# Graph attention layer on one core: record stores and row copies issued by GpSimd, small columns turned by TensorE, the diagonal and the layer weights loaded later, four projections placed beside the first sort

## The chip, the cores and the metric

The kernel runs on one core of a Trainium2 chip. The metric is the device time of one execution in microseconds, the median of several runs. Engines are named as the profile names them: PE (TensorE matmuls) and PEld (its weight loads), DVE (VectorE), ACT (ScalarE), POOL (GpSimd), SP (SyncE, which here only issues DMAs). The core has 16 DMA engines, which serve a queue of SP's (hardware_dynamic in the profile) and a queue of POOL's (software_dynamic).

## The reference

One layer of graph attention over 4096 nodes with 256 features, 8 heads of 32, and an adjacency matrix of int32 (some four neighbours a row beside the diagonal):

```python
mask = adj + eye(n)
q, k, v = (h @ W.T + b for each), reshaped to (n, 8, 32)
scores = einsum('nhd,mhd->hnm', q, k) / sqrt(32)
scores = where(mask == 0, -1e9, scores)
ctx = einsum('hnm,mhd->nhd', softmax(scores), v).reshape(n, 256)
h1 = layer_norm(h + ctx @ Wo.T + bo, ln1_g, ln1_b)
ff = relu(h1 @ W1.T + b1) @ W2.T + b2          # W1 is 1024 x 256
h2 = layer_norm(h1 + ff, ln2_g, ln2_b)
```

x is 4096 x 256 float32 (4.2 MB), adj is 4096 x 4096 int32 (67 MB). The kernel reads the whole of adj once, lists each row's neighbours, sorts rows by how many they have, and attends only to listed neighbours.

## The kernel before, in words

A tile is 128 rows; there are T = 32 of them. The work has these parts:

**Projections.** `project(j)` on PE multiplies tile j of x (transposed, `xT_sb`, loaded by SP) with the weights: two 128x512 matmuls for k and v and two of 128x256 for q. Each appears in the trace as four matmul records of line 1116 and four of line 1118. `take_projection(j)` on DVE (lines 770 and 772) adds the biases and writes one record of 3 x 256 words a row into one of JB = 6 buffers. `rec_store(j)` sends it to the scratch `rec_dram` (384 KB), and `x_copy` copies rows of x into the same records from memory to memory, so that one gather later brings x, q, k and v of a row. A buffer is used again only when its store of six tiles earlier has landed (`rec_out`).

**Listing.** Each tile of adj comes in two halves of 1 MB (`half_in`, 3 buffers). ACT squares each to bf16 (`cast`, line 590, 5 buffers). DVE clears the diagonal block (line 779). PE multiplies with powers of two and so packs 16 flags into one word (`pack`, line 1134 and 1138). DVE takes the largest words of two tiles and unpacks neighbour numbers (`list_rows`, lines 785 to 824).

**Sorts.** The 32 tiles form three groups of 10, 10 and 12 (TG = 10). When a group is listed, its rows are ranked by degree: `class_rows`, `spread_totals`, `rank_rows`, `turns`, `take_lists` on DVE (lines 832 to 881), `count_classes`, `place_rows`, `turn_lists` on PE (lines 1149 to 1167). After `take_lists(0)` the semaphore rec_made lets POOL gather.

**Steps.** A loop of 47 steps, written into each engine's own order: step n gathers (POOL, lines 531 and 535; GB = 6 gathers in flight, and a ring of 42 slots that holds the rows), scores (DVE, line 938 on), weighs (ACT, 605), sums values (DVE, 955 to 966), projects the context (PE, 1190 to 1198), and for pairs of tiles runs the norms and the two feed-forward matmuls (1218 and 1231). Casts, packs and lists of the remaining 40 halves run between, four casts a step at first.

Before the loop stand 10 steps `a` of the first group: PE does `project` for the tiles of JSTEP[a] and then packs two halves. JSTEP shares all 32 projections over these ten steps, three or four each. All orders are written out by hand; no scheduler moves anything. SP issues in this order, and each instruction waits for what it needs with all later ones behind it: a half, the row copy, the stores of the step before (which wait for DVE), a half, the next xT tiles (which wait for PE). After them come all remaining weights, the vectors, four small columns, three halves, the diagonal's 4096 words, and the other halves. ACT waits for all constants (`consts_in`) before the loop, as PE and DVE do.

A second path (`dense`) stands at the end and runs only when a flag says that some row has too many neighbours. `flag_bad_rows` in step 20 needs the diagonal (`diag_in`).

## Time and profile before

| what | value |
|---|---|
| median of 3 runs | 680.5 us (680.41 to 680.86) |
| the profiled execution | 682.82 us |
| its span in the trace | 681.0 us |
| PE busy | 514.9 us (76%) |
| DVE busy | 480.3 us (71%) |
| POOL busy | 333.0 us (49%) |
| ACT busy | 319.8 us (47%) |
| mean of DMA over the span | 217 GB/s, 147.76 MB |

The profiled execution is one run of the program with the profiler on; its span begins and ends with the first and the last instruction, and 1.8 us lie around it. No engine is busy for the whole span, and the stages have different limits, so the shares above decide nothing by themselves. The span falls into the first group's ten steps (to 124 us), its sort (to 143 us), the steps that still load adj (to some 362 us), and those that don't.

### The profile page before, as it was taken

How to read it: one execution, taken by the hardware profiler on the slowest of the kernel's cores; microseconds unless marked ns; L12 is line 12 of the kernel's file. 1: busy time of each engine (PE TensorE's matmuls, PEld its weight loads, DVE VectorE, ACT ScalarE, POOL GpSimd, SP SyncE). 2: the span in 40 equal slices, each digit the busy share in tenths (PEclk: the TensorE clock that was granted, in tenths of full speed). 3: DMA queues.
4: the chain of work that ended last, by engine and by line, in shares of the span. 5: the costliest groups of instructions: out<-in, count | busy, mean ns of one | idle time of the engine just before them, and what ended most of it. 6: DMA issues, size and time to landing. Idle time of an engine off the chain costs nothing.

```text
span 681.0 us, 8271 instructions
## 1 busy us (share of the span) xinstructions
PE 514.9 (76%) x2353; PEld 392.7 (58%) x2353; DVE 480.3 (71%) x1149; ACT 319.8 (47%) x673; POOL 333.0 (49%) x342
## 2 busy tenths in 40 slices
PE   2899999353455467878598797998999577999990
PEld 1565565242333355657486576776877455777880
DVE  7454666745878898898977999799855799960121
ACT  1534244236364254656474343564554534555641
POOL 6100000047650446885377087888888888621113
PEclk9899999787777687878798798998999788999995
DMA  8999999999999566778375034546553344300001
GB/s 232 355 406 404 372 404 401 371 318 418 409 418 378 226 224 266 265 235 288 143 270 163 9 117 115 155 128 180 153 166 97 108 144 125 94 23 16 17 16 48
DMA packets 55968, 147.76 MB, mean 217 GB/s; under 512 B 14781, under 2 KB 29885, under 8 KB 47729
## 3 DMA queue, kind: packets, MB, share of 16 engines
q1 hardware_dynamic: 36016, 92.05, 36.1%
q0 software_dynamic: 19904, 55.16, 25.3%
q8 instruction: 21, 0.34, 0.2%
q14 instruction: 27, 0.21, 0.1%
HBM read 141.32 MB, written 20.97 MB: 238 GB/s over the span
## 4 chain that ended last, share of the span: by engine, by line
DVE 44%; PE 38%; issue 7%; POOL 4%; DMA 2%; ACT 2%; POOLq 1%; DVEq 0%; ACTq 0%
PE bank L1231 9%; PE bank L1134 7%; PE bank L1218 6%; PE bank L1116 6%; DVE ring L958 6%; DVE score L939 5%; DVE ring L938 5%; DVE ring L962 4%; POOL ring L535 3%; PE bank L1118 3%; DMA ring<-rec_scratch,rec 2%; DVE words_left L788 2%; DVE ring L763 2%; PE bank L1198 2%; DVE words L792 2%
## 5 line engine op out<-in xcount | busy, mean ns | idle before, releaser
L535 POOL DMA_INDIRECT ring<-rec_scratch,rec x172 | 221.3, 1287 | 52.4 <-issue 52.4
L590 ACT ACTIVATE adj_b_sb<-adj_i_sb 128x2048 bf16<-128x2048 int32 x64 | 121.8, 1905 | 112.6 <-DMA adj_i_sb<-in_adj 98.3
L1218 PE MATMUL bank<-h1T,w_sb 128*128 128x256 f32 x512 | 123.8, 394 | 9.6 <-ACT uT L664 9.6
L1231 PE MATMUL bank<-w_sb,uT 128*128 128x256 f32 x512 | 126.0, 402 | 3.2 <-ACT uT L664 3.1
L531 POOL DMA_INDIRECT ring<-rec_scratch,rec x32 | 42.2, 1320 | 156.8 <-issue 145.2
L1218 PEld LDWEIGHTS bank<-h1T,w_sb 128*128 128x128 f32 x512 | 99.4, 199 | 27.3 <-issue 13.8
L1231 PEld LDWEIGHTS bank<-w_sb,uT 128*128 128x128 f32 x512 | 101.4, 203 | 20.1 <-ACT uT L664 5.5
L1134 PE MATMUL bank<-adj_b_sb,bit_diag 128*128 128x256 bf16 x512 | 80.3, 322 | 14.1 <-DVE adj_b_sb L779 14.1
L664 ACT ACTIVATE uT<-bank,b_sb 128x256 f32<-128x256 f32 x128 | 58.0, 474 | 69.1 <-PE bank L1218 69.1
L1134 PEld LDWEIGHTS bank<-adj_b_sb,bit_diag 128*128 128x128 bf16 x512 | 59.1, 116 | 31.5 <-issue 13.4
L1116 PE MATMUL bank<-early,ring 128*128 128x512 f32 x128 | 63.0, 616 | 18.0 <-DMA early<-in_bv 12.4
L1190 PE MATMUL bank<-ident,ctx 128*128 128x128 f32 x64 | 15.1, 323 | 72.1 <-DVE ctx L966 72.0
L938 DVE TENSOR_TENSOR ring<-ring 128x1280 f32<-128x1280 f32 (+6 forms) x32 | 59.3, 1852 | 9.4 <-DMA ring<-rec_scratch,rec 9.4
L958 DVE TENSOR_TENSOR ring<-ring,weight 128x1280 f32<-128x1280 f32 (+6 forms) x32 | 59.5, 1860 | 1.1
L939 DVE TENSOR_REDUCE score<-ring 128x40 f32<-128x1280 f32 (+6 forms) x32 | 59.3, 1853 | 1.1
L551 POOL DMA_INDIRECT out_h<-y_sb,rec x32 | 37.8, 1182 | 44.4 <-DVE shift L992 33.9
L545 POOL TENSOR_TENSOR rstd<-var,neg_half 128x4 f32<-128x4 f32 (+1 forms) x19 | 18.1, 955 | 80.8 <-DVE var L984 80.6
L1190 PEld LDWEIGHTS bank<-ident,ctx 128*128 128x128 f32 x64 | 7.9, 154 | 78.3 <-DVE ctx L966 77.6
L962 DVE TENSOR_TENSOR ring<-ring 128x512 f32<-128x512 f32 (+4 forms) x60 | 46.8, 781 | 2.1
L627 ACT ACTIVATE y_sb<-bank 128x256 f32<-128x256 f32 x32 | 12.2, 382 | 74.4 <-PE bank L1234 74.4
L1116 PEld LDWEIGHTS bank<-early,ring 128*128 128x128 f32 x128 | 23.7, 195 | 36.7 <-issue 23.4
L611 ACT ACTIVATE attT<-bank 128x256 f32<-128x256 f32 x32 | 12.1, 379 | 63.8 <-PE bank L1190 63.8
(135 smaller groups left out, 703.5 us busy)
## 6 DMA issues: line engine op xcount, KB each, us to landing
adj_i_sb<-in_adj SPq DMA_DIRECT2D x64, 1024.0 KB, 8.6
rec_scratch<-y_sb SPq DMA_DIRECT2D x12, 384.0 KB, 9.2
ring<-in_xT SPq DMA_DIRECT2D x32, 128.0 KB, 7.8
rec_scratch<-uT SPq DMA_DIRECT2D x10, 384.0 KB, 9.7
rec_scratch<-ring SPq DMA_DIRECT2D x10, 384.0 KB, 9.7
ring<-rec_scratch,rec POOLq DMA_INDIRECT x204, 4.7
rec_scratch<-in_x SPq DMA_DIRECT2D x8, 384.0 KB, 9.0
rec_scratch<-in_x SPq DMA_DIRECT2D x2, 512.0 KB, 10.9
```

The source lines that it names most:

```text
L531: pool.indirect_dma_start(ring[:, u:u + 2, :].rearrange("p u n -> p (u n)"), None, rec_dram, bass.IndirectOffsetOnAxis(rec[:, s, S:S + 1], 0),
L535: pool.indirect_dma_start(ring[:, u + 2 + i, :], None, kv_rows, bass.IndirectOffsetOnAxis(rec[:, s, i:i + 1], 0), bounds_check=2 * N - 1, ...
L590: nc.scalar.activation(adj_b_sb[:, i % BB, :], adj_i_sb[:, i % AB, :], ACT.Square, accum_out=row_sum[:, t, half:half + 1]).then_inc(adj_ca ...
L664: nc.scalar.activation(uT[:, f, :], ff1_ps_at(u, f), ACT.Relu, bias=b1_sb[:, f:f + 1])\
L938: link(nc.vector.tensor_tensor(keys, keys, ring[:, u, D:2 * D].unsqueeze(1).to_broadcast([P, c + 1, D]), ALU.mult))
L939: link(nc.vector.tensor_reduce(score[:, 0:c + 1, :], keys.rearrange("p c (h d) -> p c h d", h=H), AX.X, ALU.add))
L958: link(nc.vector.tensor_tensor(by_head, by_head, w.unsqueeze(3).to_broadcast([P, c + 1, H, DK]), ALU.mult))
L962: link(nc.vector.tensor_tensor(values[:, 0:half, :], values[:, 0:half, :], values[:, left - half:left, :], ALU.add))
L1116: nc.tensor.matmul(bank[j % 2][:, :], rows[:, k, :], wkv_sb[:, k, :], start=k == 0, stop=k == KD - 1)
L1134: ins = nc.tensor.matmul(words_ps(t), bit_diag[:, a, :], adj_b_sb[:, i % BB, c * B:(c + 1) * B], start=half == 0 and c == 0, stop=False)
L1218: ins = nc.tensor.matmul(ff1_ps_at(u, f), w1_sb[:, k, f * P:(f + 1) * P], h1T[:, k, :], start=k == 0, stop=k == KD - 1)
L1231: nc.tensor.matmul(ff2_bank(u, i)[:, 0:D], uT[:, f, i * P:(i + 1) * P], w2_sb[:, f, :], start=f == 0, stop=False)
```

## The change

The record stores and row copies move from SP's program to POOL's. JSTEP gives 28 projections to the ten steps and keeps the last four (LEFT = 4) in an eleventh entry: tiles 28 and 29 are projected before `count_classes(0)`, tiles 30 and 31 between `place_rows(0)` and `turn_lists(0)`. DVE takes them at matching places. The first sort uses banks 6 and 7 of PSUM for its results, since banks 0 to 3 now hold projections at that time. The four small vectors b1, ln1_g, ln1_b and b2 are loaded by POOL as 14 rows of 128 words into `h1T`, turned to columns by one PE transpose, and copied to `cols` by DVE. SP issues w1, w2 and the last two vectors among the halves from 27 on and the diagonal behind the last half. The waits for `consts_in` go from ACT and DVE; PE waits at the projection of the context and, for `layers_in`, at the first feed-forward matmul.

```diff
+    LEFT = 4
+    JSTEP = [range((T - LEFT) * a // TG, (T - LEFT) * (a + 1) // TG) for a in range(TG)] + [range(T - LEFT, T)]
...
+        cols = sb("cols", [P, KF + 3 * KD])
+        col_rows = h1T[0:KF + 3 * KD, 0, 0:P]
...
-        CONSTS_IN = 3 * 16 + 3 * 16 + 4 * 16
+        CONSTS_IN = 2 * 16
+        LAYERS_IN = 2 * 16 + 2 * 16
...
-            at, to = ((3, 1), (3, 1), (5, 5))[g]
+            at, to = ((6, 7), (3, 1), (5, 5))[g]
...
@@ sync: x_copy, rec_store and columns_in are gone @@
             for a in range(TG):
                 half_in(2 * a + 3)
-                x_copy(JSTEP[a])
-                if a >= 1:
-                    for j in JSTEP[a - 1]:
-                        rec_store(j)
                 half_in(2 * a + 4)
                 for j in JSTEP[a]:
                     xT_load(j + XB)
             half_in(2 * TG + 3)
-            for j in JSTEP[TG - 1]:
-                rec_store(j)
-            weights_in(consts_in, (wo_sb[:, :, :], woT), (w1_sb[:, :, :], w1T), (w2_sb[:, :, :], w2T))
-
-            for i in range(2 * TG + 4, 2 * (TG + AHEAD)):
+            weights_in(consts_in, (wo_sb[:, :, :], woT))
+            for i in range(2 * TG + 4, 2 * (TG + AHEAD) + AB):
                 half_in(i)
-            vectors_in(consts_in, (g2_sb[:, :], ln2_g), (be2_sb[:, :], ln2_b))
-            columns_in(consts_in, (b1_sb[:, :], b1), (g1_sb[:, :], ln1_g), (be1_sb[:, :], ln1_b), (b2_col[:, :], b2))
-            for i in range(2 * (TG + AHEAD), 2 * (TG + AHEAD) + AB):
+            weights_in(layers_in, (w1_sb[:, :, :], w1T))
+            half_in(2 * (TG + AHEAD) + AB)
+            weights_in(layers_in, (w2_sb[:, :, :], w2T))
+            vectors_in(layers_in, (g2_sb[:, :], ln2_g), (be2_sb[:, :], ln2_b))
+            for i in range(2 * (TG + AHEAD) + AB + 1, 2 * T):
                 half_in(i)
...             the diagonal's DMA now stands behind this loop
@@ gpsimd @@
+            for dst, v in ((0, b1), (KF, ln1_g), (KF + KD, ln1_b), (KF + 2 * KD, b2)):
+                pool.dma_start(h1T[dst:dst + v.shape[0] // P, 0, 0:P], v.rearrange("(k p) -> k p", p=P)).then_inc(col_rows_in, 16)
+            for rows in JSTEP:
+                x_copy(rows)
+                for j in rows:
+                    rec_store(j)
...
-            pool.wait_ge(x_out, TG * 16)
+            pool.wait_ge(x_out, len(JSTEP) * 16)
@@ scalar @@
-            act.wait_ge(consts_in, CONSTS_IN)
@@ vector @@
             spread_totals(0)
+            for j in JSTEP[TG][0:2]:
+                take_projection(j)
             rank_rows(0)
             turns(0)
+            for j in JSTEP[TG][2:]:
+                take_projection(j)
             take_lists(0)
...
-            dve.wait_ge(consts_in, CONSTS_IN)
+            dve.wait_ge(cols_ps, 1)
+            link(nc.vector.tensor_copy(cols[:, :], bank[2][:, 0:KF + 3 * KD]))
@@ tensor @@
+            for j in JSTEP[TG][0:2]:
+                project(j)
             count_classes(0)
             place_rows(0)
+            for j in JSTEP[TG][2:]:
+                project(j)
             turn_lists(0)
+            pe.wait_ge(col_rows_in, 4 * 16)
+            pe.wait_ge(q_taken, T)
+            nc.tensor.transpose(bank[2][:, 0:KF + 3 * KD], col_rows, ident[0:KF + 3 * KD, 0:KF + 3 * KD]).then_inc(cols_ps, 1)
             for i in range(2 * TG, 2 * (TG + AHEAD)):
                 pack(i)
-            pe.wait_ge(consts_in, CONSTS_IN)
...
             def ff1(u, f):
+                pe.wait_ge(layers_in, LAYERS_IN)
```

PE around the first sort, before: the last step's projections and packs, then the counting, placing and turning.

```order
L1118 MATMUL bank<-early,ring 128x256 x2
L1134 MATMUL bank<-adj_b_sb,bit_diag 128x256 x16
L1138 MATMUL bank<-word_no,bit_diag 128x256
L1149 MATMUL bank<-ones_bf,in_class 128x1
L1149 MATMUL bank<-ones_bf,in_class 32x1
L1156 MATMUL bank<-in_class,earlier 128x160
L1158 MATMUL bank<-earlier,total 128x160 x2
L1167 MATMUL bank<-ring 128x180 x10
```

The same place after, from tile 29's projection on (the rows of tile 28 ahead of it read alike; lines are some numbers higher):

```order
L1121 MATMUL bank<-early,ring 128x512 x2
L1123 MATMUL bank<-early,ring 128x256 x2
L1151 MATMUL bank<-ones_bf,in_class 128x1
L1151 MATMUL bank<-ones_bf,in_class 32x1
L1158 MATMUL bank<-in_class,earlier 128x160
L1160 MATMUL bank<-earlier,total 128x160 x2
L1121 MATMUL bank<-early,ring 128x512 x2
L1123 MATMUL bank<-early,ring 128x256 x2
L1121 MATMUL bank<-early,ring 128x512 x2
L1123 MATMUL bank<-early,ring 128x256 x2
L1169 MATMUL bank<-ring 128x180 x10
```

Two projections now stand ahead of the counting, and two more between placing and turning. DVE at the same sort, before, from the totals to the ranks:

```order
L840 COPY rec_list<-row_no 128x10
L841 COPY rec_list<-deg 128x10
L846 CAST total<-bank 128x128
L846 CAST total<-bank 32x128
L854 TENSOR_TENSOR placed<-in_class,bank 128x160
L855 TENSOR_REDUCE rank<-placed 128x10
```

And after, where the bias additions of tiles 28 and 29 (lines 770 and 772) stand between them:

```order
L846 CAST total<-bank 128x128
L846 CAST total<-bank 32x128
L770 TENSOR_TENSOR ring<-bank,early 128x512
L772 TENSOR_TENSOR ring<-bank,early 128x256
L770 TENSOR_TENSOR ring<-bank,early 128x512
L772 TENSOR_TENSOR ring<-bank,early 128x256
L854 TENSOR_TENSOR placed<-in_class,bank 128x160
L855 TENSOR_REDUCE rank<-placed 128x10
```

The same four instructions, for tiles 30 and 31, stand once more between L874 and L881. SP's queue from the end of the ten steps, before and after:

```order
L420 DMA rec_scratch<-y_sb 128x768 x2
L388 DMA wo_sb<-in_woT 128x2x256
L388 DMA w_sb<-in_w1T 128x2x1024
L388 DMA w_sb<-in_w2T 128x8x256
L392 DMA g_sb<-in_ln_g 128x256
L392 DMA be_sb<-in_ln_b 128x256
L397 DMA b_sb<-in_b 128x8x1
L397 DMA g_sb<-in_ln_g 128x2x1
L397 DMA be_sb<-in_ln_b 128x2x1
L397 DMA b_col<-in_b 128x2x1
L403 DMA adj_i_sb<-in_adj 128x2048 x3
L453 DMA diag_i<-in_adj 128x32x1
```

And after:

```order
L404 DMA adj_i_sb<-in_adj 128x2048
L394 DMA wo_sb<-in_woT 128x2x256
L404 DMA adj_i_sb<-in_adj 128x2048 x3
L394 DMA w_sb<-in_w1T 128x2x1024
L404 DMA adj_i_sb<-in_adj 128x2048
L394 DMA w_sb<-in_w2T 128x8x256
L398 DMA g_sb<-in_ln_g 128x256
L398 DMA be_sb<-in_ln_b 128x256
L404 DMA adj_i_sb<-in_adj 128x2048 x36
L439 DMA diag_i<-in_adj 128x32x1
```

The small columns are gone from it, the diagonal is last, and three halves stand ahead of w1.

## Rows read from the trace of the kernel before

**Rows 1.** The page: its span, and the chain that ended last, by engine.

```profile
span 681.0 us, 8271 instructions
DVE 44%; PE 38%; issue 7%; POOL 4%; DMA 2%; ACT 2%; POOLq 1%; DVEq 0%; ACTq 0%
```

**Rows 2.** Windows: stretch, length, busy us of each engine, clock, DMA share, GB/s.

```profile
20.00:40.00 20.00, 18.76 (x75) 11.84 (x76) 6.59 (x17) 9.70 (x11) 0.00 (x0) 0.91 0.99 363
60.00:80.00 20.00, 19.08 (x81) 11.87 (x80) 12.50 (x43) 8.01 (x8) 0.00 (x0) 1.00 1.03 385
100.00:120.00 20.00, 19.08 (x75) 11.62 (x74) 11.13 (x42) 8.01 (x8) 0.00 (x0) 1.00 1.03 400
131.00:137.00 6.00, 0.90 (x5) 0.33 (x5) 4.91 (x13) 0.00 (x0) 0.00 (x0) 0.50 0.83 238
137.00:143.00 6.00, 5.18 (x20) 4.94 (x20) 0.76 (x1) 1.54 (x1) 0.00 (x0) 0.61 0.95 337
143.00:150.00 7.00, 3.90 (x35) 3.26 (x34) 2.94 (x11) 4.36 (x6) 4.32 (x5) 1.00 1.09 286
150.00:221.00 71.00, 30.37 (x160) 21.46 (x160) 53.24 (x189) 35.64 (x49) 35.84 (x32) 0.71 1.01 408
```

**Rows 3.** The chain in order of time, one step of the first group: start, length.

```profile
98.99 1.75 PE bank L1134 x16
100.84 1.72 PE bank L1116 x4
103.43 1.72 PE bank L1116 x4
106.01 1.72 PE bank L1116 x4
```

**Rows 4.** Timeline, 100 to 144 us: cast, packs, two takings, ranks, turning, list copy.

```profile
108.25 1.91 ACT L590 ACTIVATE adj_b_sb<-adj_i_sb 128x2048 bf16<-128x2048 int32 x1 [2.23 <-DMA adj_i_sb<-in_adj]
115.41 0.68 DVE L770 TENSOR_TENSOR ring<-bank,early 128x512 f32<-128x512 f32 x1
116.94 0.41 DVE L772 TENSOR_TENSOR ring<-bank,early 128x256 f32<-128x256 f32 x1
121.76 1.91 PE L1134 MATMUL bank<-adj_b_sb,bit_diag 128*128 128x256 bf16 x16
...
130.93 0.28 PE L1149 MATMUL bank<-ones_bf,in_class 128*128 128x1 bf16 x2 [7.15 <-DVE in_class L835]
132.51 0.32 DVE L854 TENSOR_TENSOR placed<-in_class,bank 128x160 f32<-128x160 bf16 x1 [0.78 <-PE bank L1158]
137.82 5.21 PE L1167 MATMUL bank<-ring 128*128 128x180 f32 x20 [5.35 <-DVE ring L874]
143.07 0.34 DVE L881 CAST rec<-bank 128x180 uint32<-128x180 f32 x1 [5.30 <-PE bank L1167]
144.46 1.20 POOL L531 DMA_INDIRECT ring<-rec_scratch,rec  x1 [125.32 <-issue]
144.82 1.91 ACT L590 ACTIVATE adj_b_sb<-adj_i_sb 128x2048 bf16<-128x2048 int32 x1 [1.36 <-PE bank L1134]
```

**Rows 5.** DMA issues: out, in, queue, count, KB, median us to landing.

```profile
rec_scratch<-y_sb SPq DMA_DIRECT2D x12, 384.0 KB, 9.2
rec_scratch<-uT SPq DMA_DIRECT2D x10, 384.0 KB, 9.7
diag_i<-in_adj SPq DMA_DIRECT2D x1, 16.0 KB, 12.2
```

**Rows 6.** Line 535's gathers, 143 to 205 us: ns min/median/max, then their landing.

```profile
L535 POOL DMA_INDIRECT ring<-rec_scratch,rec x29: 1002/1006/1790, 146.0 to 201.5; - x29
DMA to landing us min/median/max: 7.2/12.6/18.7
```

**Rows 7.** Timeline: the first instructions of the first two scores.

```profile
155.14 0.96 DVE L938 TENSOR_TENSOR ring<-ring 128x768 f32<-128x768 f32 x1 [1.13 <-DMA ring<-rec_scratch,rec]
164.38 1.23 DVE L938 TENSOR_TENSOR ring<-ring 128x1024 f32<-128x1024 f32 x1 [6.38 <-DMA ring<-rec_scratch,rec]
```

More of the change, by code:

```diff
@@ L85, in graph_attention_kernel @@
     AHEAD = 2
-    JSTEP = [range(T * a // TG, T * (a + 1) // TG) for a in range(TG)]
+    LEFT = 4
+    JSTEP = [range((T - LEFT) * a // TG, (T - LEFT) * (a + 1) // TG) for a in range(TG)] + [range(T - LEFT, T)]
     STEPS = T + 15
@@ L147, in graph_attention_kernel @@
         be2_sb = sb("be2_sb", [P, D])
-        b1_sb = sb("b1_sb", [P, KF])
-        g1_sb = sb("g1_sb", [P, KD])
-        be1_sb = sb("be1_sb", [P, KD])
-        b2_col = sb("b2_col", [P, KD])
+        cols = sb("cols", [P, KF + 3 * KD])
+        b1_sb = cols[:, 0:KF]
+        g1_sb, be1_sb, b2_col = (cols[:, KF + i * KD:KF + (i + 1) * KD] for i in range(3))
         be1_b2 = sb("be1_b2", [P, KD])
@@ L281, in graph_attention_kernel @@
         h1bT_ready = sem("h1bT_ready")
+        col_rows_in = sem("col_rows_in")
+        cols_ps = sem("cols_ps")
         be1_b2_made = sem("be1_b2_made")
@@ L392, in vectors_in @@
                     sp.dma_start(dst, v.partition_broadcast(P)).then_inc(signal, 16)
-            def columns_in(signal, *pairs):
-                with nc.allow_non_contiguous_dma(reason="a thousand words, once"):
-                    for dst, v in pairs:
-                        sp.dma_start(dst, v.rearrange("(k p) -> p k", p=P)).then_inc(signal, 16)
             def half_in(i):
@@ L454, in _ @@
                   .then_inc(diag_in, 16)
-            for i in range(2 * (TG + AHEAD) + AB, 2 * T):
-                half_in(i)
             def dense():
@@ L524, in _, with x_copy, rec_store @@
             pool.wait_ge(consts_made, 2)
+            def x_copy(rows):
+                at = slice(rows[0] * P, (rows[-1] + 1) * P)
+                pool.dma_start(rec_dram[at, 0:D], x[at, :]).then_inc(x_out, 16)
+            def rec_store(j):
+                pool.wait_ge(kv_taken, j + 1)
+                pool.wait_ge(q_taken, j + 1)
+                pool.dma_start(rec_dram[j * P:(j + 1) * P, D:4 * D], rec_out_sb[j % JB]).then_inc(rec_out[j % JB], 16)
             def gather(n):
@@ L646, in copy_h1 @@
             def copy_h1(u):
+                act.wait_ge(be1_b2_made, 1)
                 wait(act, ff1_ps, u * KF)
@@ L1188, in turn_ctx @@
                 wait(pe, h_ready, n - 1)
+                if n == 1:
+                    pe.wait_ge(rec_made, 1)
                 for k in range(KD):
```

14 lines of the change are left out of this document (3 added, 11 removed).

## Prediction, made before the changed kernel had run

> **What bounds the kernel now.** The page says first that no engine fills the span: the chain that ended last is DVE for 44% and PE for 38% [rows 1]. So the stages have to be read one by one, and I read the table of windows next. In the three stretches shown up to 120 us PE is busy 18.8 to 19.1 of 20 us at a clock of 0.91 to 1.00, and the DMA engines show a share of 0.99 to 1.03 at 363 to 400 GB/s [rows 2]. Two resources are full at once there. The chain in order of time says which of them sets the pace: a step is one packing and three projections, each starting 2.58 us after the one before (100.84, 103.43, 106.01), with nothing but PE in it [rows 3]. ACT does wait for adj in this stage, but cast 19 starts at 108.25 and ends at 110.2, and PE packs halves 18 and 19 only at 121.76 [rows 4]. DMA has some 11.5 us of lead left at the end of the stage.
>
> From 124 us the first sort is a chain of DVE and PE links. PE stands idle in two gaps: 7.15 us before the counting (130.93), 5.35 us before the turning (137.82) [rows 4]. Its clock is granted at 0.50 and 0.61 here, that is most of the time at the lower of its two levels, 1.2 GHz, after it has stood idle [rows 2]. The lists are copied at 143.07 and gathers begin at 144.46 [rows 4].
>
> From 143 us DMA decides again at first. The first score starts at 155.14 after 1.13 us of waiting for its gather and the second at 164.38 after 6.38 us [rows 7]. The DMA share is 1.0 up to 221 us, but DVE is busy 53.24 of 71 us, so steps there are a cycle of sum, pack and list, with DMA full of work fetched ahead [rows 2]. After 221 us nothing in the program's order around the engines changes; I let a shift reached by then pass through to the end.
>
> **The change part by part.** All times are those of the profiled execution, 682.82 us with 1.8 us around its span of 681.0; it stands 2.3 us above the median of 680.5. The change is taken as a difference in the trace and put on the median.
>
> *Four projections leave the ten steps.* 4 x 2.58 = 10.3 us of PE's time at full clock [rows 3]. The stage would end at 123.8 - 10.3 = 113.5. Below I write T for this moment.
>
> *They come back in the gaps.* Two take 5.2 us and fit the gap of 7.15 us; two more take 5.2 us and fit that of 5.35 us [rows 3, 4]. If the clock falls to the lower level they take twice as long, and the second pair would push the turning back by up to 5 us. I take the upper level, since PE has 5.2 us more to do in what was its long rest; the turning itself (5.21 us at a mean clock of 0.61) may then gain up to 1.3 us, which I leave out of the sum.
>
> *DVE takes them.* Two takings last from 115.41 to 116.94 + 0.41 = 1.94 us [rows 4]. Between totals and ranks 0.78 us of this lies under a wait for PE, so 1.2 us is added to the sort. The second pair stands while PE turns the lists (5.30 us of DVE waiting at 143.07), and costs nothing on the path to that copy [rows 4].
>
> *A new wait.* Gathers may not start before all 32 records have landed. Before, the last store had long gone out when the lists were ready. Now DVE finishes the last taking at T + 14.0 + 1.2 + 1.9 = T + 17.1 (14.0 is 137.8 - 123.8). POOL then issues the store, for which the nearest row is a gather at 1.0 us [rows 6], and waits for its landing, with 32 small fills ahead of the wait. All gathers are queued behind it on POOL. No row shows a store from POOL's queue: the nearest kind is SP's store, 9.2 to 9.7 us [rows 5]; the quickest gather that DMA delivered in the busy stretch took 7.2 us, and the slowest 18.7 [rows 6]. I take 7 to 10 and choose 8, because the store no longer stands behind megabyte halves in one queue: gathers begin at T + 17.1 + 1.0 + 8 = T + 26.1, that is 139.6 against 144.46. This leaves 4.9 of the 10.3 us. With 5 us the gain is 7.9, with 18.7 us it is below nothing (-5.8).
>
> *Stores and copies go out from POOL.* POOL is idle up to 144 us (125.32 us before its first gather), so 43 issues of about 1 us cost nothing there [rows 4, 6]. SP loses 42 issues and the waits for DVE ahead of its halves. In place of these SP waits only for ACT and PE, so halves may go out a few us sooner; nothing before 110 us waits on the path for a half, so I count zero. What it costs if that cover is gone is a rival below.
>
> The Trainium skill says in "SBUF — State Buffer", section "SBUF: two separate sides", that a DMA issued from GpSimd starves for descriptors while VectorE runs in a mode that takes the shared port. By this rule the change is a poor one, and the stores would come late. The trace has POOL issuing under a DVE at 75%: median 1.006 us, at worst 1.790 [rows 6]. By the row 0.8 us is the most that one store loses, and with six buffers none of this reaches PE.
>
> *The small columns and the diagonal.* 1,792 words for the columns and 4,096 for the diagonal move one word at a time. In the stretch at 131 to 137 us DMA moves 238 GB/s at a share of 0.83, in the next 337, and at 143 to 150, where the diagonal's 16 KB take 12.2 us to land, 286 at a share of 1.09; in the long stretch behind them 408 [rows 2, 5]. The bytes missing against 408 are 1.02, 0.43 and 0.85 MB: 2.5 + 1.0 + 2.1 = 5.6 us of DMA time. Only the third lies on the path, under the gathers for which the second score waits: -2.1 us. The diagonal now stands behind the last half, where DMA has room, and is needed in step 20 only. The transpose of 14 rows and its copy are two short instructions next to a gather that is awaited anyway: nothing.
>
> *Late weights and ACT's wait.* Cast 24 no longer waits for the columns. But cast 25 starts at 144.82 and was released by PE's packing [rows 4], which still stands behind the turning, so this by itself gives nothing; it lets half 27 go out before the sort's end. w1, w2 and two vectors (2.4 MB, 5.8 us at 408 GB/s) now stand among the halves, in the time of the sort. They are first needed by the feed-forward matmuls of step 7. The wait added to each of those 128 is long satisfied: between nothing and 0.03 us each if it were PE's own time; I take nothing.
>
> *Check against DMA.* If DMA alone ruled from 20 to 221 us, only its regained time would count: 5.6 us, and up to 1.8 us more if the first stretch rose from 363 to 400 GB/s (0.74 MB) [rows 2]. The two ways of counting, 4.9 + 2.1 = 7.0 by the path and 5.6 to 7.4 by the bytes, agree. Sum: -7.0 us, **673.5 us** on the median.
>
> **The rivals.** *The stores starve (slower).* Six buffers are in flight, and a projection in the new steps comes every 3.3 us (step of 9.2 for 2.8 of them), so the ten steps stretch as soon as a store takes more than 6 x 3.3 = 19.6 us from taking to landing. For it: DMA is full, the row copies go in rows of 1 KB through the same queue as the stores, and gathers in POOL's queue took 12.6 us at the median and up to 18.7 beside the halves [rows 6]. Against: SP's stores landed in 9.7 [rows 5], and total work isn't more. At 22 us each of 26 projections costs 0.4 us more, 10 us in all: 680.5 - 7 + 10 = 683.5. From 21 us on it eats the whole gain.
>
> The Trainium skill says in "DMA: Bandwidth & Descriptors", section "Queues, rings and completion order", that each DMA engine goes round between its queues packet by packet. By this rule a store's small packets alternate with a half's larger ones; the long landings of gathers in rows 6 agree. It is the mechanism by which this rival would come about, and I give it no more chance for that.
>
> *Everything comes through.* The last stores land within 5 us, which leaves 7.9 on the path, DMA keeps up, and the turning gains its 1.3: 7.9 + 2.1 + up to 1.3 = 10.0 to 11.3, **669.5**. For it: POOL's queue holds nothing else at that time. Against: a share of 1.0 all along.
>
> *DMA and the last store take most of it.* With 10 us of landing the path keeps 2.9 us, and w1, w2 and half 27 now under the first gathers use the room that the diagonal left, which takes the 2.1 back: **677.5**. For it: the share near 1.0 on both sides of the sort. Against: the sort has stretches of 0.83 [rows 2].
>
> *It doesn't show.* Steps after 143 us are paced by gathers and lists so that a shift is given back: 680.5. There is little for it, since steps follow one another without a fixed time.
>
> **How the numbers follow.** Forecast 673.5 with its own range of 671 to 676: 0.42. Everything through: 0.21. Most of it taken: 0.19. No change: 0.04. Starved stores: 0.14. A measurement of this kernel can tell about 0.2%, 1.4 us, from no change. Faster 0.83 (the first three, and a little of the starved case), same 0.05, slower 0.12. The range runs from 667 (below it lies a case in which the steps after 143 us gain too, 6 in 100) to 682 (the mild part of the starved case).
>
> **What would show it right or wrong.** The tenth packing should end near 113.5 us, with PE still busy 19 of 20 us; if DVE's takings wait for DMA of rec_scratch, the stores starve. The four late projections should take 2.6 us each at a clock near 1.00. Lists should be copied at about 134.0 (T + 19.3 + 1.2), and POOL's first gather stand some 5 us behind it, released by a store's landing. The windows around the sort should keep some 400 GB/s, and the diagonal should land behind 350 us unnoticed. The second score should start near 157.4. I am wrong in the first place if the stores' landing is far from 8 us, and in the second if the shift at the second score isn't the shift at the end.

## The result

The changed kernel takes 677.62 us at the median of six executions (675.1 to 678.57), against 680.68 for the kernel before in the same session. The ratio is 0.9948, with a 95% interval of 0.9924 to 0.9971. Two more timings of it, told below, gave 0.9918 and 0.9939. The mean of the three is 0.9935, a gain of 4.4 us; this first timing, with 3.1 us, is the smallest of them. I forecast 7.0. The sign and the range held, the size did not.

The profiled execution has a span of 673.4 us and took 675.1, the fastest of its six. That of before took 682.82, 2.3 above its median. The two profiles side by side therefore show 7.6 us, 3 more than the kernels differ by. Two further profiles of before have spans of 679.6, and where a milestone has to be sized below I take means over the three profiles of either kernel.

The page of the changed kernel: its span, the chain that ended last by engine, and the landing of POOL's stores (queue, count, KB, median us), to set beside [rows 1] and [rows 5]:

```profile
span 673.4 us, 8434 instructions
...
DVE 37%; PE 32%; DMA 15%; issue 6%; ACT 4%; POOL 3%; SPq 1%; POOLq 0%; DVEq 0%; ACTq 0%
...
rec_scratch<-y_sb POOLq DMA_DIRECT2D x12, 384.0 KB, 7.0
rec_scratch<-uT POOLq DMA_DIRECT2D x10, 384.0 KB, 8.1
rec_scratch<-ring POOLq DMA_DIRECT2D x10, 384.0 KB, 7.3
```

DMA has gone from 2% of the chain to 15%. Most of that lies before 88 us, where the chain now names landings of adj's halves, six pieces with 70.8 us in all, though PE is still busy for 19 of 20 us there: with 28 projections in the ten steps, PE and DMA are about equally near to being the limit. Only 17 us of it lie around the first gathers. The stores from POOL land in 7.0 to 8.1 us at the median, inside the 7 to 10 that I gave them (SP's took 9.2 and 9.7 [rows 5]).

Windows of the changed kernel (stretch, length, busy us of PE, PEld, DVE, ACT and POOL, clock, DMA share, GB/s), to set beside [rows 2]:

```profile
40.00:60.00 20.00, 19.09 (x81) 11.90 (x79) 11.33 (x41) 8.26 (x9) 4.43 (x8) 1.00 1.03 411
80.00:100.00 20.00, 18.87 (x80) 11.44 (x78) 11.17 (x41) 8.03 (x9) 4.01 (x8) 1.00 1.03 412
110.00:122.00 12.00, 9.21 (x28) 4.67 (x26) 10.84 (x48) 5.18 (x7) 2.25 (x4) 0.83 1.02 418
122.00:137.00 15.00, 12.40 (x69) 9.54 (x67) 7.74 (x16) 7.81 (x8) 2.21 (x34) 0.91 1.01 417
137.00:150.00 13.00, 0.00 (x0) 0.00 (x0) 4.16 (x26) 2.01 (x3) 10.11 (x10) 0.55 1.04 397
160.00:221.00 61.00, 28.55 (x152) 20.35 (x153) 51.15 (x174) 31.35 (x44) 25.55 (x23) 0.69 0.89 350
```

The holes of 238, 337 and 286 GB/s around the sort are closed: up to 137 us DMA now moves 411 to 418 GB/s. But from 137 to 150 us PE does nothing at all and DVE works 4.16 of 13 us, with DMA at a share of 1.04. That stretch is where the path of the forecast changes.

The timeline of the changed kernel, by engine: PE, then DVE, POOL and SP (start, length, engine, line, operation, and in brackets the idle time ahead and what ended it), beside [rows 4] and [rows 7]:

```profile
109.99 0.27 PE L1143 MATMUL bank<-word_no,bit_diag 128*128 128x256 bf16 x1
110.10 1.88 PE L1121 MATMUL bank<-early,ring 128*128 128x512 f32 x4
...
117.36 0.28 PE L1151 MATMUL bank<-ones_bf,in_class 128*128 128x1 bf16 x2 [1.94 <-DVE in_class L835]
...
119.19 3.75 PE L1121 MATMUL bank<-early,ring 128*128 128x512 f32 x4 [0.28 <-DVE ring L772]
...
127.16 3.21 PE L1169 MATMUL bank<-ring 128*128 128x180 f32 x20
...
152.87 3.57 PE L1139 MATMUL bank<-adj_b_sb,bit_diag 128*128 128x256 bf16 x16 [17.96 <-DVE adj_b_sb L779]
...
119.95 0.30 DVE L854 TENSOR_TENSOR placed<-in_class,bank 128x160 f32<-128x160 bf16 x1
...
130.41 0.35 DVE L881 CAST rec<-bank 128x180 uint32<-128x180 f32 x1 [2.03 <-PE bank L1169]
...
150.00 0.96 DVE L943 TENSOR_TENSOR ring<-ring 128x768 f32<-128x768 f32 x1 [8.37 <-DMA ring<-rec_scratch,rec]
...
155.26 1.23 DVE L943 TENSOR_TENSOR ring<-ring 128x1024 f32<-128x1024 f32 x1 [2.41 <-DMA ring<-rec_scratch,rec]
...
159.68 0.76 DVE L785 MAX8 words<-bank 128x8 f32<-128x256 f32 x2 [1.26 <-PE bank L1143]
...
128.95 0.54 POOL L518 DMA_DIRECT2D rec_scratch<-y_sb  x1 [1.73 <-DVE y_sb L772]
129.48 1.14 POOL L556 MEMSET slots_of<- 128x1 f32 x32
137.14 1.12 POOL L525 DMA_INDIRECT ring<-rec_scratch,rec  x1 [6.52 <-issue]
...
124.31 0.47 SPq L394 DMA_DIRECT2D w_sb<-in_w1T  x1
128.01 0.33 SPq L404 DMA_DIRECT2D adj_i_sb<-in_adj  x1
128.39 0.49 SPq L394 DMA_DIRECT2D w_sb<-in_w2T  x1
```

Read it against the milestones. The last packing ends at 110.26, not 113.5. The lists are copied at 130.41, by then not needed: the first gather stands behind the last store, 8.19 us from its issue, and starts at 137.14. It then takes 12.9 us to the first score at 150.00, where the kernel before took 10.7 (144.46 to 155.14). The second score is no longer what is late. DVE clears the diagonal of the next tile behind the first score, PE packs it from 152.87 after 17.96 us of rest, with 16 packs in 3.57 us where a busy PE takes 1.91, and DVE starts the next list at 159.68 when PE is done. In the kernel before that list started at 167.46, straight behind the second score.

The chain that ended last says the same, in order of time (start, length, what). Before, the second score's gather is on it, and the second score, and then the list (DVE, the words that are left):

```profile
152.52 11.84 DMA ring<-rec_scratch,rec
164.38 1.24 DVE ring L938
165.64 1.23 DVE score L939
168.25 0.90 DVE words_left L788 x3
```

After, it runs from the last store over the first gathers and the first score to the packs, and the second score isn't on it:

```profile
128.95 6.92 DMA rec_scratch<-y_sb
139.91 10.06 DMA ring<-rec_scratch,rec
150.00 0.97 DVE ring L943
152.87 3.57 PE bank L1139 x16
156.65 2.88 PE bank L1139 x16
159.68 0.77 DVE words L785 x2
```

The two further profiles of the changed kernel have the same chain there.

### The profile page after: what moved, and what is told of

It is laid out like the page before. It is cut to its first block, busy times and chain, and to the rows that moved or that the text cites. A ratio compares the mean times of both kernels' runs of the same rounds, so it can differ in the third digit from the quotient of the medians.

```text
span 673.4 us, 8434 instructions
## 1 busy us (share of the span) xinstructions
PE 513.6 (76%) x2354; PEld 391.9 (58%) x2354; DVE 480.4 (71%) x1150; ACT 319.8 (47%) x673; POOL 359.2 (53%) x389
## 4 chain that ended last, share of the span: by engine, by line
DVE 37%; PE 32%; DMA 15%; issue 6%; ACT 4%; POOL 3%; SPq 1%; POOLq 0%; DVEq 0%; ACTq 0%
DMA adj_i_sb<-in_adj 11%; PE bank L1243 8%; PE bank L1230 8%; PE bank L1139 6%; DVE ring L963 6%; DVE ring L943 5%; DVE score L944 5%; DVE ring L967 4%; POOL ring L529 3%; PE bank L1209 2%; DMA ring<-in_xT 2%; ACT adj_b_sb L590 2%; PE bank L1121 2%; DMA ring<-rec_scratch,rec 1%; DVE words_left L788 1%
## 5 line engine op out<-in xcount | busy, mean ns | idle before, releaser
L1230 PE MATMUL bank<-h1T,w_sb 128*128 128x256 f32 x512 | 125.7, 399 | 9.9 <-ACT uT L664 9.9
L1243 PE MATMUL bank<-w_sb,uT 128*128 128x256 f32 x512 | 124.1, 398 | 3.5 <-ACT uT L664 3.4
L1230 PEld LDWEIGHTS bank<-h1T,w_sb 128*128 128x128 f32 x512 | 101.1, 202 | 27.8 <-issue 13.6
L1243 PEld LDWEIGHTS bank<-w_sb,uT 128*128 128x128 f32 x512 | 100.1, 201 | 19.9 <-ACT uT L664 6.1
L1139 PE MATMUL bank<-adj_b_sb,bit_diag 128*128 128x256 bf16 x512 | 77.3, 314 | 23.0 <-DVE adj_b_sb L779 22.9
L664 ACT ACTIVATE uT<-bank,cols 128x256 f32<-128x256 f32 x128 | 58.2, 474 | 70.2 <-PE bank L1230 70.2
L1139 PEld LDWEIGHTS bank<-adj_b_sb,bit_diag 128*128 128x128 bf16 x512 | 57.1, 113 | 39.4 <-issue 22.5
L1121 PE MATMUL bank<-early,ring 128*128 128x512 f32 x128 | 64.7, 630 | 13.9 <-DMA early<-in_bv 11.2
L545 POOL DMA_INDIRECT out_h<-y_sb,rec x32 | 39.9, 1246 | 47.1 <-DVE shift L997 30.0
L539 POOL TENSOR_TENSOR rstd<-var,neg_half 128x4 f32<-128x4 f32 (+1 forms) x19 | 18.1, 954 | 78.9 <-DVE var L989 78.7
## 6 DMA issues: line engine op xcount, KB each, us to landing
ring<-in_xT SPq DMA_DIRECT2D x32, 128.0 KB, 11.9
w_sb<-in_w1T SPq DMA_DIRECT2D x1, 1024.0 KB, 11.8
```

Source lines behind the costliest of these rows:

```text
L664: nc.scalar.activation(uT[:, f, :], ff1_ps_at(u, f), ACT.Relu, bias=b1_sb[:, f:f + 1])\
L1121: nc.tensor.matmul(bank[j % 2][:, :], rows[:, k, :], wkv_sb[:, k, :], start=k == 0, stop=k == KD - 1)
L1139: ins = nc.tensor.matmul(words_ps(t), bit_diag[:, a, :], adj_b_sb[:, i % BB, c * B:(c + 1) * B], start=half == 0 and c == 0, stop=False)
L1230: ins = nc.tensor.matmul(ff1_ps_at(u, f), w1_sb[:, k, f * P:(f + 1) * P], h1T[:, k, :], start=k == 0, stop=k == KD - 1)
L1243: nc.tensor.matmul(ff2_bank(u, i)[:, 0:D], uT[:, f, i * P:(i + 1) * P], w2_sb[:, f, :], start=f == 0, stop=False)
```

## The experiments

Each time is the median of 6 to 12 executions, except for three single executions made for their profile. The ratio is that to the kernel before on the same chip in the same minutes. A "context" is the attention result of one tile; its time is the start of the DVE instruction that completes it, and there are 32 of them. The first one tells when the first steps have passed.

**The two kernels again.** No edit. The changed kernel was timed three times because executions of one program scatter by 2 to 3 us either way.

> The changed kernel once more, unedited: a second profiled execution and a closer ratio. Theory A (the early gain of 7 to 8 us is real in every execution, and the two profiled executions differ from the medians by chance, before 2.3 us slower and after 2.5 us faster): ratio near 0.993 to 0.995, the second score at 155 to 158 us, and what is lost against the first profile (673.4) is lost behind 245 us. Theory B (the early gain itself varies): the second score somewhere from 155 to 162 us. If the span is again 673 to 674 while the median stays near 677.6, profiled executions differ from timed ones.

> The changed kernel a third time, unedited, since its first two ratios were 0.9948 and 0.9918 with intervals of 0.25%. Pooled ratio near 0.993: 4 to 5 us gained. If it is 0.990 or less, my forecast of 7 us was right in size and the first timing an outlier; at 0.995 the gain is 3 us.

> The kernel before once more, unedited, timed against itself: ratio 1.000 within 0.002. Its second profiled execution shows how far the stages of one program move from run to run: theory A says the stages up to 245 us repeat within 1 us and the later ones by 2 us; theory B says that the stages from 143 to 221 us, full of DMA, move by 2 us or more.

> The kernel before, a third profiled execution. Its first two had their first contexts at 175.8 and 174.5 and times of 682.8 and 681.4. If the early stretch repeats, 174 to 176; a fast one of 678 to 680 with 175 would say that the spread comes from behind 175 us.

Changed kernel: 675.01 us, 0.9918 [0.9890, 0.9946]; 676.39 us, 0.9939 [0.9917, 0.9962]. Kernel before: 681.44 us, 1.0003 [0.9988, 1.0019], and a single execution with 681.4. The first gather of the changed kernel starts at 137.1, 138.3 and 140.4 (mean 138.6), that of before at 144.5, 143.3 and 142.9 (mean 143.6). The path to the first gather has gained 5.0 us, and the forecast gave it 4.9. At the second score the gain is 7.5 us (163.4 to 155.9), at the start of the next list 6.0 (166.5 to 160.5), and over the whole span 5.0 (680.1 to 675.0). The first context stands at 168.0, 167.7 and 170.2 against 175.8, 174.5 and 174.3.

**Without the four late projections.** All else of the change stays, and the ten steps hold the 32 projections as before:

```diff
-    LEFT = 4
+    LEFT = 0
...             JSTEP has no eleventh entry
-            for j in JSTEP[TG][0:2]:
+            for j in ():
...
-            for j in JSTEP[TG][2:]:
+            for j in ():
```

> The changed kernel with LEFT = 0: all 32 projections stand in the ten steps as before, and nothing beside the sort; the rest of the change stays. If the four moved projections carry the gain (10.3 us taken from the steps, 5 us kept after the last store's landing), this is 4 to 6 us slower than the changed kernel, about 682. If DMA alone rules the stretch from 20 to 221 us, it is within 1.5 us of the changed kernel.

> LEFT = 0 once more, since its first profile (676.5) was the fastest of its 12 executions, whose median was 681.6. If the ten steps and the gathers decide, a slower execution of the same program must differ before 175 us: the first context then ends at 174 to 175 in place of 171.8, and behind it all contexts keep one distance. If the spread comes from later stages, the first context ends at 172 again and the distance grows behind it. Ratio again 1.000 within 0.002.

Measured: 681.61 us, ratio 1.0005 [0.9985, 1.0026]; again 681.17 us, 0.9998 [0.9973, 1.0023]. By the forecast this kernel keeps the 2.1 us of relief and stands at 0.9969. Both intervals leave that out. So without the four projections all the rest of the change is worth nothing in time, and the measured gain needs them. Its four profiles show something else, which is told further down: from the second score on they are 2.7 us ahead of those of before.

**Only the stores and copies from POOL.** The kernel before, with `rec_store` and `x_copy` issued by `pool.dma_start` in place of `sp.dma_start`.

> The kernel before with one part of the change: record stores and row copies issued by POOL, their order, JSTEP and all else as before. My prediction counted nothing for this: 680.5 within 1 us. Rival: stores in a queue of their own leave SP free, halves come earlier and packs wait less, and this gives 1 to 4 us (the profile after shows the last packing 13.5 us earlier where 10.3 were counted).

Measured: 681.84 us, 1.0002 [0.9980, 1.0025]. No starving, no gain, as expected.

**Two late projections.**

```diff
-    LEFT = 4
+    LEFT = 2
```

> The changed kernel with LEFT = 2: only tiles 30 and 31 are left out of the ten steps, and they are projected ahead of the counting, so that no store leaves behind the turning. Theory A of the wait for the last stores: the steps end 5.2 us later than in the changed kernel, but the gathers follow the lists after 1.4 us in place of 6.7 to 7.9, so the first gather is issued within 1 us of the changed kernel's 137.1 to 138.3 and the time is the same within 1.5 us. If the wait cost nothing, this is 5 us slower.

Measured: 676.71 us, 0.9944 [0.9922, 0.9966], within the noise as much as with four. Its timeline on POOL:

```profile
127.24 0.54 POOL L518 DMA_DIRECT2D rec_scratch<-y_sb  x1 [0.38 <-issue]
127.77 1.14 POOL L556 MEMSET slots_of<- 128x1 f32 x32
139.13 1.12 POOL L525 DMA_INDIRECT ring<-rec_scratch,rec  x1 [10.22 <-issue]
```

Here the store had 11.9 us, and gathers waited for the lists, copied at 137.46. With four late projections the lists are ready 7 us sooner, and the gathers wait for the last store until 137.1 to 140.4. What the second pair gives up to the first gather, the wait for the last store takes back.

**The layers' weights later.** w1, w2 and the two vectors, 2.4 MB, leave the stretch of the sort:

```diff
-            weights_in(layers_in, (w1_sb[:, :, :], w1T))
-            half_in(2 * (TG + AHEAD) + AB)
-            weights_in(layers_in, (w2_sb[:, :, :], w2T))
-            vectors_in(layers_in, (g2_sb[:, :], ln2_g), (be2_sb[:, :], ln2_b))
-            for i in range(2 * (TG + AHEAD) + AB + 1, 2 * T):
+            for i in range(2 * (TG + AHEAD) + AB, 2 * T):
                 half_in(i)
+                if i == 37:
+                    weights_in(layers_in, (w1_sb[:, :, :], w1T))
...
```

and w2 behind half 39, the vectors behind 41.

> The changed kernel with one edit: w1 goes out behind half 37, w2 behind 39 and the last two vectors behind 41, in place of around half 27 where they share DMA with the first gathers. In both profiles of the changed kernel the first gather's rows arrive 12.9 us after its issue (10.7 before the change). Theory A (2.4 MB of weights stand in the way, 5.8 us of DMA, and took the relief that I had counted): the first score starts 2 to 4 us earlier after the gather's issue, and the kernel is 2 to 4 us faster than the changed one, 672 to 674. Rival B (the halves alone keep DMA full, and the weights cost the same later): within 1 us.

Measured: 673.27 us, 0.9890 [0.9858, 0.9921]. That is 3 us better than the changed kernel, as theory A has it. The first gather stands at 137.44, as in the first profile of the changed kernel, and the first score at 147.9: 10.5 us behind it in place of 12.9, and about as near as in the kernel before (10.7). The second score stands 13.2 us behind it, in place of 15.9 to 18.1. So the megabytes of w1 and w2 beside the first gathers cost the changed kernel some 3 us.

**The diagonal cleared earlier.** DVE's `clear_diagonal` for the next tile moves from behind the first score to ahead of it, alone and with the late weights:

```diff
+            for t in cleared_in(1):
+                clear_diagonal(t)
...
-                for t in cleared_in(n):
+                for t in cleared_in(n) if n != 1 else []:
```

> The changed kernel with the diagonal blocks of step 1 cleared ahead of the first score, and the weights where the change put them. By the profile after, the list of step 1 waits 1.3 us for packs that stand behind the first score: 1 to 3 us faster than the changed kernel, 672.5 to 675.5. If the DMA of the second gather rules instead, nothing.

> The late weights, and the diagonal blocks of the halves packed in step 1 cleared ahead of the first score instead of behind it. PE idles 18 us there (134.9 to 152.9) for a clearing that stands behind the score in DVE's order, falls to the lower clock, and then packs for 6.7 us, for which the next list waits. Theory A (first score, clearing, packing is the path): the list starts right after the second score, 1.3 us earlier by the profile after, 2 to 5 us together with the late weights: 670 to 673. Rival B (the second gather is the path): same as with the late weights alone.

Measured: alone 676.79 us, 0.9927 [0.9894, 0.9959]. I had expected 672.5 to 675.5; the gain over the changed kernel isn't distinguishable from none, and an interval of 2.2 us either way doesn't exclude 1 or 2 us. In its profile the list starts straight behind the second score (156.28 and 159.36), so PE is off the path there. Together with the late weights 672.2 us, 0.9861 [0.9829, 0.9892]. The timeline of the latter:

```profile
140.22 3.57 PE L1143 MATMUL bank<-adj_b_sb,bit_diag 128*128 128x256 bf16 x16 [6.91 <-DVE adj_b_sb L781]
...
149.85 1.23 DVE L947 TENSOR_TENSOR ring<-ring 128x1024 f32<-128x1024 f32 x1 [0.17 <-DMA ring<-rec_scratch,rec]
...
152.94 0.76 DVE L787 MAX8 words<-bank 128x8 f32<-128x256 f32 x2
```

The packing now lies under the wait for the gathers, and the list starts at 152.94, 6.7 us before that of the changed kernel. This is the lowest median of the study. Its interval meets that of the late weights alone, so the clearing's own part (some 2 us) is likely rather than shown.

> Late weights and early clearing with LEFT = 2. If the wait for the last stores takes back what the second pair of moved projections gives, this equals the version with LEFT = 4 (672.2) within 1.5 us, with the first gather issued near 139 in both.

The same with `LEFT = 2`: 678.25 us, 0.9951 [0.9932, 0.9970]. With the weights late and the clearing early, four late projections are better than two by 0.9% (6 us). I had expected otherwise. The first gather comes at 140.8 here, against 138.6, and the second score at 158.84, against 149.85: the loss has come by then, under the gathers. Why they take longer I did not follow.

**What stands beside the last store.** The wait of 8 to 10 us can be long because SP's large transfers share the DMA engines. Two ways to hold them back. The diagonal's 4,096 single words go ahead of w1:

```diff
+            with nc.allow_non_contiguous_dma(reason="the diagonal's four thousand words, once"):
+                sp.dma_start(diag_i[:, :], adj.rearrange("r c -> (r c)")[0:N * N:N + 1].rearrange("(t p) -> p t", p=P))\
+                  .then_inc(diag_in, 16)
             weights_in(layers_in, (w1_sb[:, :, :], w1T))
```

or SP waits ahead of w1 for the last store to have landed:

```diff
+            sp.wait_ge(rec_out[(T - 1) % JB], len(range((T - 1) % JB, T, JB)) * 16)
             weights_in(layers_in, (w1_sb[:, :, :], w1T))
```

> The changed kernel with one edit: the diagonal's 4096 words go out ahead of w1 and half 27, near their old place, not behind the last half. My prediction counted 2.1 us for their leaving the stretch under the first gathers: 677 to 679. Theory A (that relief is taken by other DMA work, as LEFT = 0 has it and is no faster than the kernel before): the same as the changed kernel within 1.5 us.

> The early diagonal a second time, since a gain of 3 us for bringing back what the change had put off is against my prediction, which counted 2.1 us the other way. Ratio 0.989 within 0.002, and the last store again 5 to 7 us from issue to the first gather. If the ratio is 0.993 or more, the first timing was chance and the diagonal's place makes no difference.

> The changed kernel with one wait more: SP issues w1 and all behind it (half 27, w2, the vectors) only when the last record store has landed. In two profiles of the changed kernel the last store takes 9.3 and 9.7 us from its issue to POOL's first gather; with the diagonal's words in SP's queue, which held w1 back from 124.8 to 134.8 us, it took 5.9. Theory A (SP's megabyte transfers beside it make the last store late): here too 5 to 7 us, the first gather at 134.5 to 136.5, and 1 to 4 us faster than the changed kernel. But the first gather's own rows may then come later behind w1 and w2, which would take some of it back. Rival B (the diagonal's own words did it, or chance): 9 to 10 us as before and the same time.

Of the diagonal I had expected 677 to 679, or no difference. Measured: diagonal early 672.99 us, 0.9888 [0.9859, 0.9916], and again 674.67 us, 0.9912 [0.9890, 0.9934]. SP held: 674.59 us, 0.9905 [0.9882, 0.9928]. The diagonal early, SP, POOL and DVE of its timeline:

```profile
124.82 0.47 SPq L433 DMA_DIRECT2D diag_i<-in_adj  x1
125.34 9.40 SPq L394 DMA_DIRECT2D w_sb<-in_w1T  x1
134.79 0.46 SPq L404 DMA_DIRECT2D adj_i_sb<-in_adj  x1
...
130.29 0.54 POOL L518 DMA_DIRECT2D rec_scratch<-y_sb  x1 [1.55 <-DVE y_sb L772]
130.82 1.14 POOL L556 MEMSET slots_of<- 128x1 f32 x32
136.22 1.12 POOL L525 DMA_INDIRECT ring<-rec_scratch,rec  x1 [4.25 <-issue]
...
145.31 0.96 DVE L943 TENSOR_TENSOR ring<-ring 128x768 f32<-128x768 f32 x1 [2.44 <-DMA ring<-rec_scratch,rec]
```

And SP and POOL of the kernel in which SP waits:

```profile
120.75 4.16 SPq L404 DMA_DIRECT2D adj_i_sb<-in_adj  x2
134.31 0.38 SPq L394 DMA_DIRECT2D w_sb<-in_w1T  x1
...
128.66 0.54 POOL L519 DMA_DIRECT2D rec_scratch<-y_sb  x1 [0.68 <-DVE y_sb L773]
...
135.57 1.12 POOL L526 DMA_INDIRECT ring<-rec_scratch,rec  x1 [5.24 <-issue]
```

With the single words ahead of it, w1's issue held SP for 9.40 us, from 125.34 to 134.79. The words worked as a brake: nothing large entered SP's queue until about the time at which the last store landed (134.9). SP's wait, without the words, does the same and gains as much, which speaks for this reading. From the store's issue to the first gather it took 5.9 and 7.1 us (6.9 with SP's wait), where the three profiles of the changed kernel show 8.2, 9.3 and 9.7. The first score comes 9.1 to 9.6 us behind the first gather, in place of 12.5 to 13.0. It may be that in the kernel before, too, the small words kept megabytes away from its gathers for part of the time; that was not tested.

Not all of the lead lasts. With SP's wait the next list starts at 153.62, 6.9 us ahead of the mean of the changed kernel, but the third context is only 2.9 ahead and the time 2.0. The chain of that kernel passes through the late landing of a half:

```profile
141.02 19.08 DMA adj_i_sb<-in_adj
```

**All of it together.** Late weights, early clearing and the diagonal ahead of the remaining halves.

> The changed kernel with all three edits that helped: the diagonal's words behind half 26, weights behind halves 37 to 41, the clearing of step 1 ahead of the first score. If they add, 672.2 (late weights and clearing) less some 2: 669 to 671. If late weights and the early diagonal do the same (both empty SP's queue while POOL's last stores and first gathers run), it is 672 within 1.

Measured: 673.78 us, 0.9889 [0.9864, 0.9915]. That is above both forecasts, and the gains do not add. In its profile the last store takes 7.1 us to the first gather, but the first score then comes 13.1 us behind that gather, against 8.5 in the kernel with the weights late and the clearing early. Why, I did not follow.

**One program, several paths.** The kernel without late projections was executed twice more with the profiler on, to see why that kernel's profiles had its first context 4 us ahead of the first profile of before while its times showed nothing.

> LEFT = 0, a third profiled execution. The first two had times of 678.2 and 679.4, 2 to 3 us under the median of the 24 timed ones, and their first contexts ended at 171.8 and 171.9. If this one is slower (681 to 684), the first context says where its time is lost: at 174 to 175 the relief of the early stretch isn't in every execution; at 172 it is there and is given back behind it.

> LEFT = 0, a fourth profiled execution, for the same question: first context at 172 with a time of 681 or more means that the gain is given back later; at 174 or more, that it wasn't there.

Measured: 677.2 and 681.8 us, the same program. Against the first profile of before, the four profiles of it stand 4.1, 3.9, 3.6 and 3.0 us ahead at the first context, and 4.6, 4.2, 6.3 and 1.2 ahead at the thirty-first. The last two part between contexts 7 and 12. Windows of the faster of them, then of the slower, in that stretch:

```profile
305.00:338.00 33.00, 24.27 (x126) 19.75 (x127) 30.57 (x70) 18.79 (x39) 16.95 (x15) 0.90 0.64 234
```

```profile
305.00:338.00 33.00, 23.00 (x117) 18.29 (x115) 31.07 (x65) 18.48 (x37) 14.42 (x12) 0.79 0.56 195
```

The slower one has a clock of 0.79 in place of 0.90 and gets less done on PE in the same 33 us. Behind the twelfth context the profiles of all kernels keep their distances to some 0.4 us up to the thirty-first, but for jumps of 1 to 1.3 us at contexts 18, 22 and 24. What sets the path there is not settled. Nor is why a first context that is 2.1 to 3.1 us ahead of the mean of the three profiles of before shows nothing in 24 timed executions. In the four profiled ones the lead lasts: 2.7 us at the second score (160.8 against 163.4) and 2.7 over the whole span (677.4 against 680.1).

## Why the forecast was too large, step by step

T is, as in the forecast, the end of the last packing of the ten steps.

*Four projections leave the ten steps: larger than said.* The last packing ends 13.5 us earlier in the first pair of profiles (123.78 to 110.26) and 11.4 in the means over three (122.7 to 111.3), not 10.3. The new division gives the first step two projections and no step four. The first packing's row of words ends at 22.39 in place of 27.60 us in the first pair, 5.2 earlier, and 3.4 earlier in the means, where one projection less explains 2.58. So of the 3 us above the forecast in the first pair two are chance.

*They come back in the gaps: right for the first pair, half right for the second.* The first pair (from 110.10) hid wholly: the counting starts 7.1 us behind the last packing, as before. The third projection met the lower clock level, 1.2 GHz: the windows have 0.50 from 119 to 124.5 us, after PE had stood idle for most of 115.3 to 119.2, and its four wide matmuls took 3.75 us. The turning started 16.9 us behind the last packing instead of 14.0. But it then ran at full clock, 3.21 us against 5.21. The lists were copied at T + 20.1, forecast T + 20.5, since two errors cancel. I had named the slow case and taken the other.

*DVE takes them: right.* The ranks start 1.0 us later than before, relative to T (forecast 1.2).

*The wait for the last store: right in kind, near in size.* Issue at T + 18.7 (forecast T + 17.1), first gather at T + 26.9 (forecast T + 26.1). The means over three profiles give 5.0 us by the path to the first gather, for 4.9 forecast; that it fits so closely is luck, since in the means T comes 1.1 us earlier than forecast and the first gather 1.2 us later relative to T (T + 27.3). POOL's rows show the wait to be the bound, and that `LEFT = 2` gains about as much agrees.

*POOL's issues: right.* They cost nothing, as the run shows in which only stores and copies moved (1.0002). The Trainium skill's rule in "SBUF — State Buffer", section "SBUF: two separate sides", by which DMA issued from GpSimd starves while VectorE runs in a mode that takes the shared port, did not show: over all 32 stores the issue took 539 to 583 ns, with DVE busy for 62 of the 100 us from 30 to 130. No run shows which of DVE's instructions run in such a mode, so this is no test of the rule.

*The second score's relief of 2.1 us, and its passing to the end: this step failed.* I put 2.1 us on the path "under the gathers for which the second score waits", and let a shift reached by then pass through to the end. At the second score it is all there: from the first gather to it the three profiles of before take 19.9 us in the mean and those of after 17.3, which is 2.5 less. With the 5.0 of the first gather that makes 7.5 us, for 7.0 forecast. But after the change the path no longer runs through the second score. It runs from the first score over DVE's clearing and two slow packings to the next list, which starts 8.4 to 9.7 us behind the first score. In the kernel before, DVE went from the second score to that list without a rest; now it waits 1.3, 0.4 and 2.5 us for PE. So 6.0 us are left at the list. The rest is lost behind it: 5.0 are left over the spans of these profiles, and 4.4 in the timings. Where these go isn't settled.

What makes the first score late is the other half of the same step. The hole at 143 to 150 us did close, from 286 to 397 GB/s at 137 to 150. Among what filled it were w2 and two vectors, behind w1: 2.4 MB in all, issued from 124.31 on, 6 us of all DMA engines at 397 GB/s, in front of and beside the gathers for the first score. I had placed them "in the time of the sort" as free. With the sort 12 us earlier, w1 lands at 136.1 and w2 at 140.3 (11.8 and 11.9 us each, against 9.2 and 8.9 before), and the first gather is issued at 137.14. The time from there to the first score grew by 2.1 us (means 10.7 and 12.8), so that of the 5.0 us gained at the first gather 2.8 are left at the first score. That this costs time is shown: with the weights moved away the ratio is 0.9890, 7.5 us in place of 4.4, and keeping w1 out until the last store had landed gave 0.9888, 0.9912 and 0.9905.

That the diagonal's leaving gave the relief at the second score is not shown. With its words back near their old place the kernel is faster, not slower. When only stores and copies moved, the words stayed in SP's queue and had landed at 144.5 us, 0.9 us behind the first gather; from it to the second score took 17.9 us there, too, and the time stayed the same. Without late projections the relief is in all four profiles but in neither of the two timings.

*The check by bytes* agreed by chance. Of its 5.6 us 2.1 are the same ones in another unit, and the other 3.5 have nothing to do with the 4.9 of the path. Bandwidth regained says how much is carried, not whose.

*The rivals.* Of the four, "DMA and the last store take most of it" (677.5) named half of the mechanism and nearly the time: w1, w2 and half 27 under the first gathers. I gave it 0.19. Its other half, 2.9 us kept on the path to the first gather, did not come (5.0 were kept). The store landings spoke against the starved stores. In that rival 6 x 3.3 is 19.8 and not 19.6, and a store of 21 us would cost some 6 us, not quite the whole gain; neither changes the argument.

*Not seen at all:* that the next tile's clearing and packing, which stand behind the first score, could end later than the second score. I had the right row of before, where 6.38 us of waiting for DMA ended last [rows 7], and kept it as the path of after. Moving the clearing alone takes PE off this path in the profile, but its timing can't tell 1 or 2 us from none; with the weights late as well the list starts 7.5 us earlier than in the mean of the changed kernel, and 5 us of that reach the end.

## What to carry to other kernels

When a change both fills a hole in the DMA rate and moves transfers, write down which bytes go into the hole, and who waits for the ones beside them. A gain belongs to the wait that is on the path after the change, not to the one that was on it before: here the second score gained all that was forecast, when the path had moved to the first score and the packing behind it. And before a profile pair is read to a few us, take a second profile of each, since one program's executions differ by as much.

## What the runs showed of the hardware

- A transfer of 4,096 single words held the next issue of the same queue for 9.40 us. A store from POOL that was under way in that time landed in 4.7 and 5.9 us (6.9 to 8.5 in the three profiles of the changed kernel), and in 5.6 when SP waited instead. The first three gathers, issued behind the hold, landed in 6.3 to 7.6 us, against 8.9 to 10.2 in the changed kernel, but in 9.0 to 10.3 in the kernel with all three edits. The Trainium skill says in "DMA: Bandwidth & Descriptors", section "Queues, rings and completion order", that each DMA engine goes round between its queues packet by packet; the landings of the store agree, though they do not prove it.
- A plain store of 384 KB issued by POOL cost it 0.54 us, against 1.0 for a gather, and landed in 7.0 to 8.1 us at the median beside a full queue of SP's.
- The same 16 packs take 1.91 us on a PE that has been busy and 3.57 after 17.96 us of rest (and after 6.91 in the kernel with late weights and early clearing). The granted clock is 0.50, the lower level of 1.2 GHz, from 152.5 to 157 us in the one and from 140 to 144 us in the other.
